# Decoder of an attention GRU: scores column by column on TensorE, fused scans, and wider gate matmuls in place of idle ones

## What was changed

- Scores: the matmuls with V_rows that write each row's score along the free axis stay, for the maximum alone. Beside them, 16 matmuls of one column (4 chunks x 4 sequences) take 32 columns of `bent` as weights and write the scores with the positions on the partitions. They go into a PSUM tile that holds -1e30 once and for all in the places of the other sequences, and the exponential reads that tile. The transpose on VectorE and the addition of the mask go away.
- Gates: each gate matmul now has 48 columns, with the 12 columns repeated four times; only one copy (for N: its place in a row of 12) is read. Five of the six idle matmuls go away. N's scan covers 48 elements and gives both the reset part and the candidate; the order becomes R, N, Z.
- Fused scans: one scan replaces the product with the reset gate and the addition (`reset_h`, `new_arg`, and the sum `rest_h`); the scan of the state takes three elements per sequence and works in place, so that `mix_terms` goes away.
- The input terms of the gates move from the update to the end of the attention half; `state_part(2)` moves to the start of the next half.

```diff
-                        to = gate_ps[c][g].rearrange("p (b n) -> p n b", n=TERMS)[:, PARTS:TERMS, :]
-                    for i in range(PARTS):
-                        e.matmul(rest_ps[g].rearrange("p (i b) -> p i b", b=GB), Uh_parts[:, i, at:at + H], state_parts(g),
-                                 start=False, stop=True, skip_group_check=True)
+                    to = gate_ps(N, g).rearrange("p (b w n) -> p w n b", b=GB, n=PARTS)[:, 0:3:2, :, :]
+                    twice = state_parts(g).rearrange("p (w i) b o -> p w i (b o)", w=1).broadcast_to([P, 2, PARTS, GB])
+                    for i in range(PARTS):
+                        e.matmul(to, Uh_parts[:, i, at:at + H], twice, start=False, stop=True, skip_group_check=True)
...
                 def gate(c, g):
                     at = GATE_COLS[c] * H
-                    to = gate_ps[c][g].rearrange("p (b n) -> p n b", n=TERMS)[:, 0:PARTS, :]
                     for q in range(CHUNKS):
+                        parts = upper(prob[:, g, :, q, :]).rearrange("p (o i) b -> p o i b", o=1)
                         for i in range(PARTS):
-                            last = e.matmul(to, enc_gate[:, g * CHUNKS + q, i, at:at + H], upper(prob[:, g, :, q, :]),
+                            last = e.matmul(gate_copies(c, g), enc_gate[:, g * CHUNKS + q, i, at:at + H],
+                                            parts.broadcast_to([P, COPIES, PARTS, GB]),
                                             start=False, stop=True, skip_group_check=True)
...
-                def score(g, k):
+                def score(g, k, other):
+
                     e.wait_ge(s_bent, k)
                     for j in range(GB):
-                        last = e.matmul(score_ps[g][j * BLOCK:(j + 1) * BLOCK, :], V_rows[:, :], bent[:, g, j, :],
+                        last = e.matmul(rep_ps[g][j * BLOCK:(j + 1) * BLOCK, :], V_rows[:, :], bent[:, g, j, :],
                                         start=True, stop=True, tile_position=(0, j * BLOCK))
                     last.then_inc(s_score, 1)
+
+                    if other is not None:
+                        e.wait_ge(s_total, other)
+                    for q in range(CHUNKS):
+                        for j in range(GB):
+                            col = q * GB + j
+                            last = e.matmul(score_ps[g][j * BLOCK:(j + 1) * BLOCK, col:col + 1],
+                                            bent[:, g, j, q * BLOCK:(q + 1) * BLOCK], V_rows[:, 0:1],
+                                            start=True, stop=True, tile_position=(0, j * BLOCK))
+                    last.then_inc(s_scored, 1)
...
                     if upd:
                         g, t, k = upd
-                        input_and_state_terms(g, t, k)
+                        state_terms(g, k)
                         prob_total(g, k)
                         gate(R, g)
+                        gate(N, g)
                         gate(Z, g)
-                        gate(N, g)
                     if att:
                         g, t, k = att
-                        score(g, k)
-                        for n in range(6):
-                            e.matmul(pair[2 + g][:, HALF + P:2 * HALF], ident_bf[:, :], enc_gate[:, n, 0, :],
-                                     start=True, stop=True)
+                        score(g, k, upd[2] if upd else None)
+                        idle(g, 1 if upd else 6)
+                        input_terms(g, t)
...
                     if att:
                         g, t, k = att
-                        e.wait_ge(s_masked, k)
+                        e.wait_ge(s_scored, k)
                         e.wait_ge(s_max, k)
-                        e.activation(prob[:, g, 0, :, :], masked[:, g, :, :], ACT.Exp,
+                        e.activation(prob[:, g, 0, :, :].rearrange("p q b -> p (q b)"), score_ps[g], ACT.Exp,
                                      bias=neg_max[:, g:g + 1]).then_inc(s_prob[0], 1)
...
-                        e.wait_ge(s_gate_ps[R], k)
-                        e.tensor_reduce(rest_h[:, g, :], rest_ps[g].rearrange("p (i b) -> p b i", b=GB), AX.X,
-                                        ALU.add).then_inc(s_rest_h, 1)
+                        e.reciprocal(steps[:, g, :, TERMS], total[:, g, :]).then_inc(s_inv, 1)
+                        e.wait_ge(s_inv, k)
+                        scan_gate(g, R, k)
+                        scan_gate(g, N, k)
                     if att:
                         g, t, k = att
                         state_part(g, 1, k)
                     if upd:
                         g, t, k = upd
-                        e.wait_ge(s_inv, k)
-                        scan_gate(g, R, k)
                         scan_gate(g, Z, k)
...
-                        e.scalar_tensor_tensor(reset_h[:, g, :], tr[:, g, :], 1.0, rest_h[:, g, :],
-                                               ALU.add, ALU.mult).then_inc(s_reset, 1)
...
-                        e.scalar_tensor_tensor(mix_terms[:, g, :, 1], tz[:, g, :], 1.0, neg_h[:, g, :],
-                                               ALU.add, ALU.mult).then_inc(s_old, 1)
-                        e.wait_ge(s_reset, k)
                         e.wait_ge(s_arg[N], k)
-                        e.tensor_tensor(new_arg[:, g, :], reset_h[:, g, :], arg[:, g, N, :, TERMS - 1],
-                                        ALU.add).then_inc(s_newarg, 1)
+
+                        e.tensor_tensor_scan(new_arg[:, g, :, :].rearrange("p b n -> p (b n)"),
+                                             reset[:, g, :, :].rearrange("p b n -> p (b n)"),
+                                             arg_new[:, g, :, :].rearrange("p b n -> p (b n)")[:, PARTS - 1::TERMS], 0.0,
+                                             ALU.mult, ALU.add).then_inc(s_newarg, 1)
                     if att:
                         g, t, k = att
                         e.wait_ge(s_score, k)
-                        e.transpose(turned[:, g, :, :].rearrange("p q r -> p (q r)"), score_ps[g]).then_inc(s_turned, 1)
-                        e.tensor_reduce(neg_max[:, g:g + 1], score_ps[g], AX.X, ALU.max, negate=True).then_inc(s_max, 1)
-                        e.wait_ge(s_turned, k)
-                        e.tensor_tensor(masked[:, g, :, :], turned[:, g, :, 0:GB],
-                                        other_batch[:, :].rearrange("p (o b) -> p o b", o=1).broadcast_to([P, CHUNKS, GB]),
-                                        ALU.add).then_inc(s_masked, 1)
+                        e.tensor_reduce(neg_max[:, g:g + 1], rep_ps[g], AX.X, ALU.max, negate=True).then_inc(s_max, 1)
```

More of the change, by code:

```diff
@@ L1049, in second_remainder @@
                             ALU.subtract).then_inc(s_xg[2], 1)
-        state = sb("state", [P, GROUPS, PARTS, GB, 2])
-        neg_h = sb("neg_h", [P, GROUPS, GB])
+        MIX = 3
+        state = sb("state", [P, GROUPS, PARTS, GB, MIX])
         halves = sb("halves", [P, GB])
@@ L1057, in build_block @@
         TERMS = 2 * PARTS
-        steps = sb("steps", [P, GROUPS, GB, TERMS])
-        mix_steps = sb("mix_steps", [P, GROUPS, GB, 2])
+        ALL = 4 * PARTS
+        steps = sb("steps", [P, GROUPS, GB, ALL])
+        mix_steps = sb("mix_steps", [P, GROUPS, GB, MIX])
         s_select = sem("s_select")
@@ L1065, in state_parts @@
         def state_parts(g):
-            return upper(state[:, g, :, :, 1])
+            return upper(state[:, g, :, :, MIX - 1])
         with nc.Block() as block:
@@ L1110, in _ @@
                 e.memset(steps[:, :, :, 0:1], 0.0)
+                e.memset(steps[:, :, :, PARTS:PARTS + 1], 0.0)
+                e.memset(mix_steps[:, :, :, 1:2], 1.0)
                 e.affine_select(out=other_batch[:, :], in_=other_batch[:, :], compare_op=ALU.is_ge, fill=-1e30,
@@ L1117, in _ @@
                     cond = vecT[:, COND + g * GB:COND + (g + 1) * GB]
-                    e.tensor_scalar(state[:, g, 0, :, 1], cond, -2.0, 1.0, ALU.mult, ALU.mult).then_inc(s_state[0], 1)
-                    e.tensor_scalar(neg_h[:, g, :], cond, -1.0, 1.0, ALU.mult, ALU.mult).then_inc(s_neg_h, 1)
+                    e.tensor_scalar(state[:, g, 0, :, MIX - 1], cond, -2.0, 1.0, ALU.mult, ALU.mult).then_inc(s_state[0], 1)
+                    e.tensor_scalar(state[:, g, 0, :, 1], cond, -1.0, 1.0, ALU.mult, ALU.mult).then_inc(s_neg_h, 1)
                 second_remainder(e, 0)
@@ L1163, in build_block @@
             s_score = sem("s_score")
-            s_turned = sem("s_turned")
+            s_scored = sem("s_scored")
             s_max = sem("s_max")
-            s_masked = sem("s_masked")
+            s_others = sem("s_others")
             s_prob = [sem(f"s_prob{i}") for i in range(PARTS)]
@@ L1172, in build_block, with gate_ps, gate_copies @@
             s_arg = [sem(f"s_arg{c}") for c in range(3)]
-            s_rest_h = sem("s_rest_h")
             s_tr = sem("s_tr")
             s_tz = sem("s_tz")
-            s_reset = sem("s_reset")
+            s_reset_zero = sem("s_reset_zero")
```

(104 more changed lines are left out.)

24 lines of the change are left out of this document (4 added, 20 removed).

## The program it belongs to

```python
def step(h, x_t):
    hid = jnp.broadcast_to(h[:, None, :], (Bn, Sn, Hn))
    combined = jnp.concatenate([hid, enc_hiddens], axis=2)
    score = jnp.tanh(jnp.einsum('bsk,kh->bsh', combined, W_att))
    score = jnp.einsum('bsh,h->bs', score, V_att[:, 0])
    attn = jax.nn.softmax(score, axis=-1)
    context = jnp.einsum('bs,bsh->bh', attn, enc_hiddens)
    inp = jnp.concatenate([x_t, context], axis=1)
    gz, gr, gh = jnp.split(inp @ Wi + b, 3, axis=1)
    rz, rr, rh = jnp.split(h @ Uh, 3, axis=1)
    z = jax.nn.sigmoid(gz + rz)
    r = jax.nn.sigmoid(gr + rr)
    hh = jnp.tanh(gh + r * rh)
    h_new = z * h + (1.0 - z) * hh
    return (h_new, h_new)
_, outs = jax.lax.scan(step, last_hidden, jnp.swapaxes(dec_seq, 0, 1))
```

## The kernel as it stood

| what | value |
| --- | --- |
| median of 3 runs | 1124.26 us |
| profiled execution: its time / its span | 1124.61 us / 1122.9 us |
| busy, whole span | PE 88%, PEld 66%, DVE 77%, ACT 55%, POOL 23% |
| 600 to 800 us (inside the decoder) | PE 200.00, PEld 155.62, DVE 172.97, ACT 134.42 us busy; granted TensorE clock 1.00 |
| matmuls of the gates (L1269), 128x12 | x9216, mean 173 ns |
| idle matmuls (L1295), 128x384 | x1536, mean 329 ns |
| exponential (L1324) waits for the masked scores (L1403) | 70.1 us idle ahead of it over the kernel |
| parts of the exponentials (L1332) wait for ACT (L1324) | 76.5 us |

### One profiled run, no edit

One profiled execution on the slowest core, in us unless ns is written; L12 is line 12 of the kernel. 1 busy time (PEld: TensorE's weight loads), 2 busy tenths in 40 slices (PEclk: granted clock), 3 DMA queues, 4 the chain that ended last, 5 costly groups with the idle time before them and its releaser, 6 DMA issues. The chain is left out here.

```text
span 1122.9 us, 49418 instructions
## 1 busy us (share of the span) xinstructions
PE 986.7 (88%) x17689; PEld 735.8 (66%) x17690; DVE 865.7 (77%) x5542; ACT 618.2 (55%) x2240; POOL 254.0 (23%) x722
## 2 busy tenths in 40 slices
PE   5766449989099999999999999999999999999972
PEld 2555315555057777777777777777777777777751
DVE  4897634444568888888888888888888888888877
ACT  4453213333046666666666666666666666666640
POOL 3443245666411111111111111111111111111111
PEclk9798669999589999999999999999999999999995
DMA  9700921110100000000000000000000000000000
GB/s 294 230 1 1 153 45 31 38 33 23 48 1 1 0 0 0 0 0 0 0 0 0 0 0 0 0 0 0 0 0 0 0 0 0 0 0 0 0 1 19
DMA packets 31602, 25.86 MB, mean 23 GB/s; under 512 B 10205, under 2 KB 24426, under 8 KB 31322
## 3 DMA queue, kind: packets, MB, share of 16 engines
q1 hardware_dynamic: 30074, 22.49, 7.7%
q0 software_dynamic: 1504, 3.09, 0.9%
HBM read 19.91 MB, written 5.66 MB: 23 GB/s over the span
## 5 line engine op out<-in xcount | busy, mean ns | idle before, releaser
L1295 PE MATMUL pair<-enc_gate,ident_bf 128*128 128x384 bf16 x1536 | 295.4, 329 | 0.0
L1269 PE MATMUL pair<-prob,enc_gate 128*128 128x12 bf16 x9216 | 269.5, 173 | 0.0
L1269 PEld LDWEIGHTS pair<-prob,enc_gate 128*128 128x128 bf16 x9216 | 250.9, 96 | 0.0
L1295 PEld LDWEIGHTS pair<-enc_gate,ident_bf 128*128 128x128 bf16 x1536 | 129.6, 98 | 117.8 <-issue 51.7
L1226 POOL TENSOR_TENSOR neg_h<-state,halves 128x4 f32<-128x4 f32 x256 | 51.3, 201 | 629.1 <-DVE state L1411 629.1
L1309 ACT ACTIVATE bent<-enc_pre,hp 128x128 f32<-128x128 f32 x512 | 177.8, 394 | 8.6
L1332 DVE TENSOR_TENSOR prob<-prob 128x16 f32<-128x16 f32 x512 | 89.5, 175 | 85.3 <-ACT prob L1324 76.5
L1344 DVE TENSOR_TENSOR_SCAN arg<-steps,pair 128x24 f32<-128x24 f32 x768 | 126.9, 193 | 8.9
L1324 ACT ACTIVATE prob<-masked,neg_max 128x16 f32<-128x16 f32 x256 | 78.7, 308 | 70.1 <-DVE masked L1403 70.1
L1356 DVE TENSOR_TENSOR args<-enc_pre,hp 128x256 f32<-128x256 f32 x256 | 108.9, 425 | 4.3 <-ACT hp L1306 2.6
L1319 ACT ACTIVATE mix_terms<-new_arg 128x4 f32<-128x4 f32 x256 | 52.8, 206 | 106.8 <-DVE new_arg L1395 106.8
(11 more groups left out here) (241 smaller groups left out, 1687.9 us busy)
## 6 DMA issues: line engine op xcount, KB each, us to landing
W_sb<-in_L_ffn_W_dram SPq DMA_DIRECT2D x8, 1024.0 KB, 9.6
rows<-slots_in SPq DMA_DIRECT2D x31, 64.5 KB, 1.8
slots_in<-zeros SPq DMA_DIRECT2D x1, 1984.0 KB, 19.9
moe_g<-in_L_ffn_gamma_dram SPq DMA_DIRECT2D x1, 1024.0 KB, 19.3
moe_b<-in_L_ffn_beta_dram SPq DMA_DIRECT2D x1, 1024.0 KB, 12.6
gathered<-y_tok SPq DMA_DIRECT2D x8, 128.0 KB, 2.5
resid<-in_x_dram SPq DMA_DIRECT2D x1, 512.0 KB, 4.4
ctx_tok<-in_ctx_dram SPq DMA_DIRECT2D x1, 512.0 KB, 5.6
```

The costliest lines, as they stand in the source:

```text
L1269: last = e.matmul(to, enc_gate[:, g * CHUNKS + q, i, at:at + H], upper(prob[:, g, :, q, :]), start=False, stop=True, skip_group_check=True)
L1295: e.matmul(pair[2 + g][:, HALF + P:2 * HALF], ident_bf[:, :], enc_gate[:, n, 0, :], start=True, stop=True)
```

## Timing with the edit

Run time went up by 10.4%.

The changed kernel takes 1242.19 us, median of 4 runs (1241.15 to 1244.41), against 1125.28 us of the kernel before on the same chips (4 runs): a ratio of 1.1044, 95% interval 1.1026 to 1.1063. It is slower by about 117 us.

The account below looks back on a forecast made before the run. The prediction took the decoder's loop from exponential to exponential, 2.97 us per half, as the bound. All terms together were to save 0.14 us per half, 256 x 0.14 = 36 us of 1124, giving 1088 us, between 1056 and 1135.

Parts of the forecast that it names:

- the wider gate matmuls should fit under their weight loads: Decoder's 36 gate matmuls per half: 48 columns at the idle matmuls' pace take 24 ns, within 29 ns spacing; 0.05 us allowed.
- The column scores: End of each half on TensorE: 32 one-column matmuls, 7 to 16 ns each; exponential at 705.1 to 705.4 instead of 705.46.
- The strongest way to the other side: Column matmuls 24 ns or more apart take 0.8 us, delay exponential and next state 0.17 us: 1167 us; no separate chance.
- The scan of the state 0.2 to 0.3 us earlier: On VectorE in each half: five instructions ahead of the state's scan go, so it comes 0.2 to 0.3 us earlier.
- Which loop closes: Decoder half: a chain over three engines, from one exponential to the next, closes the loop, 2.97 us per half.
- The clock: Second rival: the clock, granted at 1.00, may fall with fewer columns streamed through TensorE; no size or separate chance given.

## Afterwards

### Why the prediction was wrong

The forecast was 1088 us, between 1056 and 1135, with 0.72 for faster; measured are 1242.19 us.

**The main cause: the 48-column gate matmuls write strided places of PSUM (the memory that TensorE writes to), and that makes them 42 ns apart in place of 25.** The 36 of a half take 1.69 us instead of 1.05, and they stand in the loop, between the new state and the next score matmuls. With nothing changed but the places that they write, neighbouring instead of strided, the same 36 matmuls took 1.06 us and the kernel 1117.65 us instead of 1242.19, which is 0.993 of the kernel before (0.9907 to 0.9954). That kernel's sums are not the decoder's: it shows the price, and one with neighbouring places and the right sums was not measured. With nothing but the wide gate matmuls, and one idle matmul in place of six, the kernel before took 1278.43 us (one run) instead of 1127.46.

**The step that failed: "the wider gate matmuls should fit under their weight loads".** The forecast took the pace of a column from the idle matmuls, 24 ns for 48, and allowed 0.05 us for all 36; it was 0.64. The idle matmuls write 384 neighbouring places, about 1.15/6 us for 384 columns, at most 0.5 ns a column. The gate matmuls write with their columns six places apart (R and Z) or twelve (N), and 42 ns for 48 is 0.87 ns a column. At 12 columns this price could not be seen: twelve times 0.87 are 10 ns (an estimate from the 42 ns), under the 25 ns that every gate matmul takes anyway. The Trainium skill, TensorE: Matmul & The Clock Gate, Back-to-back issue gap, has a floor of about 25 ns between matmuls of up to 64 columns; the 12-column ones and the 48-column ones with neighbouring writes agree with it (25 ns each). The Trainium skill, PSUM — Partial Sum Buffer, Specifications (TRN2), has any non-contiguous pattern slow matmuls significantly; the 42 ns at 48 columns agree, while the 12 strided columns at 25 ns show nothing of it.

**The column scores: right.** The forecast said 7 to 16 ns for each of the 32; the weight loads, 0.47 us for 32 of 111 ns, are (0.47 - 0.11) / 31 = 12 ns apart, and the exponential starts 0.87 us after the first score matmul instead of 1.17, inside the 0.06 to 0.36 us that was forecast. What released it, though, was not the last column matmul, as the forecast had it (706.46 + 0.45 = 706.91), but VectorE's maximum behind it (706.71 + 0.29 = 707.00), 0.09 us later, so that this time was met partly by luck. The strongest way to the other side in the forecast, column matmuls 24 ns apart, didn't happen; the time went the other way by the part of the change that the forecast had priced at 0.05 us.

**The scan of the state 0.2 to 0.3 us earlier: wrong.** The forecast counted the instructions that leave VectorE. Against the score matmuls in front of it the scan gained 0.07 us (0.99 against 1.06): the maximum still stands ahead and takes 0.29 us instead of 0.25, and behind it an instruction on the update gate (`mix_steps`) has moved, on which the scan waits.

**Which loop closes: incomplete.** The forecast drew it from exponential to exponential. That held in the kernel before and in the one with only the gates wide: the matmul that sums the exponentials starts 0.06 us after VectorE has their last part ready. In the kernel before ScalarE's tanh of the attention was just as late: the score matmuls, which read it, started 0.06 us after its end. In the changed kernel the sum starts only 0.15 us after the last part, behind the state's matmuls, and ahead of those TensorE waits 0.17 us for the scan of the state. So the half is closed by the loop from scan to scan, and its terms give its length: the gates 0.64 us more, the way from the scan to the first gate matmul 0.15 less (0.78 for 0.93, as the input terms' matmuls no longer stand there), the way from the score matmuls to the scan 0.07 less, together 0.42 us, the difference between the 3.39 us of a half and the 2.97 before. The 0.30 us saved ahead of the exponential are no term of this sum. Every fourth half is longer by another 0.19 us, 12 us in all, for a reason that no run shows. With the gates as cheap as before (the neighbouring writes) the score matmuls wait 0.19 us for that tanh, in a third loop, from the scan over the tanh; a half is 2.91 us, and the rest of the change gave 7 us, not the 36 that were forecast. With the gates wide in both kernels the rest gave 34 us (losses of 151 and 117 us, each against its own kernel before).

**The clock: held.** It was 1.00 (the 2.4 GHz level) with the 48-column gates. The fear had its reason, though: with 12-column gates and one idle matmul the granted clock was 0.50 (the 1.2 GHz level) through the decoder and the kernel took 1229.89 us. And with 12-column gates and six idle matmuls at the full clock it took 1221.88, since the six and the input terms now stand between the column scores and the state's matmuls, and the new state waited 0.50 us for them. Of the forms of the change tried at a clock of 1.00, only the one with wide gates at 25 ns was faster than the kernel before, by 7 us, and its sums are not the decoder's.

### What to carry to other kernels

A matmul made wider for free must be costed by where its columns land: look up the distance from start to start of a matmul of the same output pattern, not that of a filler with neighbouring writes. A small strided matmul that runs at the pace of any small matmul (here 25 ns with 12 strided columns) shows nothing of the price that more columns will have. When several loops over the same engines are nearly equally long, shortening one end of one of them pays only until another closes; find which instruction TensorE waits for ahead of its first matmul of the loop.

### What was not expected of the hardware

- Strided writes into PSUM lengthen the distance of 48-column bf16 matmuls by two thirds: 41 ns against 25 in one kernel, with the same clock (1.00), the same number of columns and the same kind of weight load. Stride and repeats of the moving operand cost nothing to be seen there: 25 ns with them.
- Float32 weight loads of 128x32 with one column each, in turn over the four column positions, ran 12 ns apart (0.47 us for 32).
- Between a stride of 24 bytes (R and Z) and one of 48 (N) no difference is seen: in the trace of the changed kernel the matmuls of all three gates start 42 to 43 ns apart. Other strides were not tried.
